# One of the last norm's four residual sums, moved into the middle of VectorE's split of a tile

## What was changed

For the last norms of sequences 0 to 13, the sum of tile 0 leaves the head of tick 2 on VectorE and stands in tick 1, in the split of block A's tile, between `combine(T3)` and `rest(S3_T3)`. The sums of tiles 1 to 3 stay at their place in tick 2, and so do all four of sequences 14 and 15. No instruction is added or taken away, and no operand changes.

```diff
             for k in ticks:
                 for b in last_norm_due(k, R_EVAC):
-                    for s in range(ST):
+                    for s in range(1 if b + 2 < B else 0, ST):
                         r_evac(b, s)
...
                     combine(b, which, T1)
                     combine(b, which, T3)
+                    for n in last_norm_due(k + 1, R_EVAC):
+                        r_evac(n, 0)
                     rest(b, which, S3_T3)
                     combine(b, which, T2)
                     combine(b, which, T4)
                     rest(b, which, S2_T2)
```

## The computation

```python
out = jax.nn.silu(scale * _layer_norm(x, gamma, beta) + shift)      # block A, norm over (S, D)
out = out @ W_in + b_in
out = jax.nn.silu(scale * _layer_norm(out, gamma, beta) + shift)
x = out @ W_out + b_out + x
h = jax.nn.gelu(x @ Wi[expert] + bi[expert], approximate=False)     # block B, 512 -> 2048
o = h @ Wo[expert] + bo[expert]                                     # 2048 -> 512
r = o + x
mu = jnp.mean(r, axis=-1, keepdims=True)                            # the last norm
var = jnp.mean(jnp.square(r - mu), axis=-1, keepdims=True)
y = (r - mu) * jax.lax.rsqrt(var + LN_EPS) * gamma[expert] + beta[expert]
```

## Baseline

| | before |
|---|---|
| median of 3 runs | 1762.91 us (1762.43 to 1763.22) |
| profiled execution: its time | 1762.18 us |
| profiled execution: its span | 1760.2 us |
| TensorE (PE) busy | 1749.2 us, 99% |
| VectorE (DVE) busy | 1466.8 us, 83% |
| ScalarE (ACT) busy | 1053.8 us, 60% |
| granted TensorE clock | 0.999 |

### One profiled run, no edit

One profiled execution on the slowest core, in us unless ns is written; L12 is line 12 of the kernel. 1 busy time (PEld: TensorE's weight loads), 2 busy tenths in 40 slices (PEclk: granted clock), 3 DMA queues, 4 the chain that ended last, 5 costly groups with the idle time before them and its releaser, 6 DMA issues.

```text
span 1760.2 us, 25797 instructions
## 1 busy us (share of the span) xinstructions
PE 1749.2 (99%) x8947; PEld 1482.3 (84%) x8947; DVE 1466.8 (83%) x2471; ACT 1053.8 (60%) x1699; POOL 88.6 (5%) x137
## 2 busy tenths in 40 slices
PE   9999999999999999999999999999999999999998
PEld 6888888888888888888888888888888888888887
DVE  7987979888798887978879788797888879888585
ACT  5766556565655656556665566655666556565543
POOL 1000000000000000000000000000000000000000
PEclk9999999999999999999999999999999999999999
DMA  6332423324233242332323324243242433323231
GB/s 258 99 100 76 139 95 97 122 76 146 77 116 114 77 136 87 123 102 98 120 74 123 111 96 124 65 134 99 97 135 63 138 97 96 123 76 123 84 132 60
DMA packets 71555, 189.57 MB, mean 108 GB/s; under 512 B 13955, under 2 KB 18051, under 8 KB 71300
## 3 DMA queue, kind: packets, MB, share of 16 engines
q1 hardware_dynamic: 62642, 183.95, 32.6%
q10 hardware_dynamic: 8786, 3.99, 1.3%
HBM read 171.10 MB, written 16.81 MB: 107 GB/s over the span
## 4 chain that ended last, share of the span: by engine, by line
PE 76%; DVE 14%; ACT 5%; issue 4%; DMA 1%; SPq 0%; DVEq 0%; ACTq 0%; POOL 0%
PE out_acc L641 31%; PE hid_ps L641 29%; PE blk_ps L730 14%; ACT work L899 2%; DVE work L1195 2%; DVE h_lo L1109 1%; DVE g_lo L1109 1%; PE blk_ps L641 1%; ACT L882 1%; DVE wo_lo L1109 1%; DVE wi_lo L1109 1%; DVE x_turned L1347 1%; DVE work L1205 1%; ACT g_hi L886 1%; DMA cond_a<-in_cond_w 1%
## 5 line engine op out<-in xcount | busy, mean ns | idle before, releaser
L641 PE MATMUL hid_ps<-x_hi,wi_hi 128*128 128x512 f32 x1020 | 399.8, 392 | 0.4 <-DVE wi_lo L1109 0.3
L641 PE MATMUL hid_ps<-x_lo,wi_hi 128*128 128x512 f32 x1020 | 398.2, 390 | 0.0
L641 PE MATMUL out_acc<-wo_hi,g_hi 128*128 128x512 f32 x1012 | 394.9, 390 | 3.0 <-DVE x_turned L1371 2.9
L641 PE MATMUL hid_ps<-x_hi,wi_lo 128*128 128x512 f32 x1020 | 396.9, 389 | 0.0
L641 PE MATMUL out_acc<-wo_hi,g_lo 128*128 128x512 f32 x1012 | 393.9, 389 | 0.0
L641 PE MATMUL out_acc<-wo_lo,g_hi 128*128 128x512 f32 x1012 | 393.8, 389 | 0.0
L882 ACT ACTIVATE g_sb<-hid_ps,bi_sb 128x512 f32<-128x512 f32 x256 | 175.6, 686 | 219.2 <-PE hid_ps L641 214.0
L1109 DVE TENSOR_TENSOR g_lo<-g_sb,g_hi 128x512 fp32r<-128x512 f32 x253 | 172.2, 681 | 127.3 <-ACT g_hi L886 125.8
L840 ACT ACTIVATE wo_hi<-stage 128x512 fp32r<-128x512 f32 x253 | 159.8, 632 | 146.8 <-PE out_acc L641 126.3
L641 PEld LDWEIGHTS out_acc<-wo_hi,g_hi 128*128 128x128 f32 x1012 | 190.0, 188 | 47.5 <-issue 8.5
L641 PEld LDWEIGHTS hid_ps<-x_hi,wi_lo 128*128 128x128 f32 x1020 | 191.5, 188 | 40.8
(11 more groups left out here) (202 smaller groups left out, 2437.4 us busy)
## 6 DMA issues: line engine op xcount, KB each, us to landing
stage<-in_expert_w SPq DMA_DIRECT2D x256, 512.0 KB, 3.5
x<-in_xT SPq DMA_DIRECT2D x64, 256.0 KB, 3.3
out_y<-x_turned SPq DMA_DIRECT2D x63, 256.0 KB, 3.2
rows<-in_expert_rows SPq DMA_DIRECT2D x16, 512.0 KB, 4.6
mv_all<-mv_dram ACTq DMA_DIRECT2D x30, 128.0 KB, 3.4
affine_sb<-in_affine SPq DMA_DIRECT2D x3, 512.0 KB, 9.7
w_raw<-in_W SPq DMA_DIRECT2D x2, 512.0 KB, 6.3
w_raw<-in_W_in SPq DMA_DIRECT2D x4, 256.0 KB, 9.7
```

What stands on the lines that cost most here:

```text
L641: last = pe.matmul(dst, w[wp], xs[xp], start=start and i == 0, stop=stop and i == 2)
```

## Forecast, written ahead of the run

The prediction took TensorE, busy 99% of the span, to bound the kernel. 14 moved sums at 0.38 us were to save 5.2 us, giving 1757.7 us, range 1756.7 to 1760.9.

## Measured

The kernel needs nearly the same time, 0.44% less.

| | before | after |
|---|---|---|
| median of 6 runs | 1762.79 us (1761.83 to 1763.39) | 1755.19 us (1754.12 to 1755.73) |
| ratio, 95% interval | | 0.9956 (0.9945 to 0.9967) |
| profiled execution: time, span | 1762.18, 1760.2 us | 1755.73, 1753.8 us |
| TensorE busy | 1749.2 us | 1745.2 us |
| VectorE busy | 1466.8 us | 1466.5 us |

The change makes the kernel 7.6 us faster (5.8 to 9.7 us by the interval).

The account below looks back on a forecast made before the run.

Parts of the forecast that it names:

- The stop and its place: First down matmul of a sequence: TensorE waits for VectorE's sum of tile 0, 13 times, 2.9 us idle; should go.
- a margin of about 0.3 us: Tile 1's sum ends at 921.97 us, its down matmul comes at 922.4 us, leaving about 0.3 us after its semaphore.
- The gap on VectorE: VectorE idles 0.70 us between T3 and S3_T3's remainder; sum of 0.61 to 0.69 us fits, delay at most 0.1 us.
- The cost of a stop: First down matmul starts 0.61 us behind the last up matmul instead of 0.23: 0.38 us each, 14 give 5.2 us.
- Nothing should take it back: On TensorE no other wait on this scale is repeated per sequence, so the 5.2 us gain should stay.

## Looking back

### Why the prediction was right in direction and short in size

**The stop and its place: right.** The prediction said that TensorE stops once per sequence at the first down matmul, for VectorE's sum of tile 0, and that an earlier sum ends this. Before, 13 waits were recorded there, 2.9 us in all; after, none. It also said that the sum of tile 1 keeps a margin of about 0.3 us: that sum ends at 919.07 us and its matmul starts 0.44 us later, at 919.51, and no step of the down is longer than 0.23 us in any of the 14 sequences. With only seven of the 14 sums moved the kernel took 1758.26 us, and just the seven others still stopped. With the sum moved, but the matmul made to wait for the second sum too, so that the stop returned, the kernel took 1760.58 us.

**The gap on VectorE: right, with the reason put loosely.** T3 is one of the tile's differences that VectorE makes and ScalarE rounds; VectorE then makes the remainder. It was said that the 0.70 us between T3 and its remainder hold the sum, with at most 0.1 us of delay. The remainder starts 0.70 us after T3 in both kernels. The gap is ScalarE's rounding of what T3 has just written (0.63 us, begun 0.04 us behind T3), so it moves along with T3: with the sum one place earlier, between T1 and T3, the 0.70 us stayed idle and the kernel took 1760.80 us. An added VectorE instruction of the same length, whose result nobody reads, put into the gap of the kernel before gave 1763.45 us against 1762.69 us without it, within the spread; put ahead of the sums it gave 1771.58 us against 1762.64.

**The cost of a stop: this term was mis-sized.** This is the step that failed. The stop was counted as the gap alone, 0.61 less 0.23, 0.38 us, and 14 of them as 5.2 us (14 times 0.38 is 5.3). The 13 steps around the stop took 48.01 us in the 14 sequences before and 41.26 us after: 6.75 us, 0.48 us each. The further 0.10 us lie behind the gap: the stopped matmul is 0.30 us ahead of the next one instead of 0.23, its weight load having started only 0.03 us ahead of it, and the next ones keep up to 0.24 us. This stood in the trace of the kernel before. With 6.75 us the time would have been 1756.0 us (1762.79 less 6.75); the measured 1755.19 us is below even that, within the interval of the ratio, and no place in the traces shows the remaining 0.8 us. The range ended at 1756.7 us, 1.0 us below the forecast, and so had no room for the 1.4 us that the sum left out.

**"Nothing should take it back": true, but not for the reason given.** The prediction argued that no other wait of this size repeats per sequence. A list of waits does not show how near the others are. A sequence has 16 ticks; at `up` of tick 11 the remainder of its weights is ready only about 0.2 us ahead of TensorE in the median sequence, and in some it is already late. The change made TensorE 0.48 us earlier per sequence and would have eaten that margin; it stayed at about 0.2 us because the sum went into idle time, so that VectorE, busy from tick 2 to tick 10 but for short pauses and one wait of 0.7 to 1.7 us for a store, was one slot earlier as well. With that slot filled again by an instruction whose result nobody reads, behind the other sums, the first down matmul still did not wait, but TensorE stopped at tick 11 instead, the stretch of ticks 11 and 12 grew by 8.1 us in all, and the kernel took 1763.12 us, as before the change.

**The main cause.** The gain is the end of TensorE's stop at the first down matmul of 14 sequences: 6.75 of the 6.79 us by which the stretch from the first quarter product to the last matmul became shorter. It is kept because the sum was put where VectorE was idle. Neither half is enough: the stop removed without a saved slot gives 1763.12 us, the slot saved with the stop kept 1760.58 us, both together 1755.19 us. The Trainium skill, "Perfetto Trace Analysis", section "Optimization Strategy", reads a gap that repeats on the engine that should be saturated as a possible lack of buffers for the next tile. The trace agrees in that the matmul waited for a bank of `out_acc` to be freed, 13 times in the record; but no buffer was added here, and an earlier release of the same bank was enough.

### What to carry to other kernels

Measure a stop of TensorE from start to start, and include the steps behind it, against the same steps of a turn that has no stop: here the list of waits had 0.22 us, the gap 0.38 us and the whole 0.48 us. Before counting a removed stop as gained, look at how long ahead of its use each later input is ready, since waits with a small margin are in no list and can cost a little even so, as the last section shows. And when an instruction has to be moved on a busy engine, move it into that engine's wait for another engine's answer, behind the instruction that asks and not ahead of it: with the sum one place further up, ahead of T3, 5.6 us of the 7.6 were lost.

### What the runs showed that was not expected

Two waits of TensorE, in ticks 2 and 11, both hang on VectorE and trade with each other. An added VectorE instruction of about 0.6 us in each of 14 sequences, used by nobody, cost 8.9 us ahead of the sums, 7.9 us behind them in the changed kernel, and 0.8 us in the gap. In the first case nearly all of it was paid in tick 2 (8.3 us), in the second all of it in ticks 11 and 12 (8.1 us).

An input that comes just in time costs something without a wait in the list. In the kernel after, at `up` of tick 12 of one sequence:

```profile
335.24 0.69 DVE L1109 TENSOR_TENSOR wi_lo<-stage,wi_hi 128x512 fp32r<-128x512 f32 x1
335.84 0.28 PE L730 MATMUL blk_ps<-h_hi,w_lo 128*128 128x256 f32 x1
335.98 0.19 PEld L641 LDWEIGHTS hid_ps<-x_hi,wi_hi 128*128 128x128 f32 x1
335.98 0.50 PE L641 MATMUL hid_ps<-x_hi,wi_hi 128*128 128x512 f32 x1
336.31 0.39 PE L641 MATMUL hid_ps<-x_lo,wi_hi 128*128 128x512 f32 x1
```

The remainder is ready at 335.93 us and the matmul comes 0.14 us behind the one before it, instead of 0.12. But its weight load starts together with it, and the step behind it takes 0.33 us instead of 0.23. At `up` of ticks 11 and 12 of this kernel, sequences in which the weight load starts 0.16 us or more ahead of its matmul have a next step of 0.22 to 0.23 us; those with 0.06 us or less have 0.28 to 0.34 us. So in these traces a margin has to cover the weight load too.
